# A decoder layer's attention output projection: from two fp32 products to three passes of rounded parts

**Profile.** One profiled execution on the slowest core, in us unless ns is written; L12 is line 12 of the kernel. 1 busy time (PEld: TensorE's weight loads), 2 busy tenths in 40 slices (PEclk: granted clock), 3 DMA queues, 4 the chain that ended last, 5 costly groups with the idle time before them and its releaser, 6 DMA issues.

```text
span 984.7 us, 29858 instructions
## 1 busy us (share of the span) xinstructions
PE 924.1 (94%) x10845; PEld 822.1 (83%) x10845; DVE 663.6 (67%) x1977; ACT 607.5 (62%) x1531; POOL 386.9 (39%) x639
## 2 busy tenths in 40 slices
PE   6899999999999999999888999999999999999950
PEld 4788888888888888888777999999999999999950
DVE  3577877877877778878653677575755775665536
ACT  3556656666566666676665576565755675665536
POOL 0324544554554566555533432222322323232223
PEclk9999999999999999999999999999999999999985
DMA  8111141112111121113012552523435433523228
GB/s 280 51 34 56 56 148 42 59 55 66 51 40 56 56 67 56 56 40 125 24 39 47 123 139 44 139 44 60 124 55 137 94 89 54 130 46 48 43 39 334
DMA packets 57361, 79.90 MB, mean 81 GB/s; under 512 B 5728, under 2 KB 46048, under 8 KB 57120
## 3 DMA queue, kind: packets, MB, share of 16 engines
q1 hardware_dynamic: 41504, 58.50, 18.6%
q0 software_dynamic: 13536, 18.16, 10.9%
q10 hardware_dynamic: 2208, 1.73, 0.6%
HBM read 52.10 MB, written 29.71 MB: 83 GB/s over the span
## 4 chain that ended last, share of the span: by engine, by line
PE 80%; ACT 7%; DVE 6%; issue 4%; DMA 2%; POOL 1%; ACTq 0%; DVEq 0%; SPq 0%; POOLq 0%
PE bank L828 16%; PE bank L511 12%; PE bank L842 11%; PE bank L844 5%; PE bank L647 4%; PE bank L673 4%; PE bank L573 3%; PE bank L694 3%; PE bank L718 3%; PE bank L598 3%; PE bank L626 3%; PE bank L593 2%; ACT h_f L1171 2%; PE bank L732 2%; ACT last_out L1243 1%
## 5 line engine op out<-in xcount | busy, mean ns | idle before, releaser
L828 PE MATMUL bank<-xs_hi,w_both 128*128 128x256 f32 x1152 | 241.0, 286 | 0.6 <-DVE xs_lo L1471 0.5
L1721 POOL DMA_INDIRECT residual_sum<-y_w,meta_i x72 | 119.5, 1660 | 294.1 <-DVE y_w L1543 261.7
L1165 ACT ACTIVATE h_parts<-bank,bfc_s 128x256 fp32r<-128x256 f32 x288 | 140.0, 486 | 153.1 <-PE bank L828 150.4
L1501 DVE TENSOR_TENSOR h_parts<-h_f,h_parts 128x256 fp32r<-128x256 f32 x288 | 121.3, 425 | 138.8 <-ACT h_f L1171 136.2
L842 PE MATMUL bank<-w_both,h_parts 128*128 128x512 f32 x544 | 200.0, 398 | 1.1 <-DVE h_parts L1501 1.1
L828 PEld LDWEIGHTS bank<-xs_hi,w_both 128*128 128x128 f32 x1152 | 190.5, 189 | 8.3 <-issue 1.5
L828 PE MATMUL bank<-xs_lo,w_both 128*128 128x256 f32 x576 | 162.4, 282 | 0.0
L844 PE MATMUL bank<-w_both,h_parts 128*128 128x256 f32 x544 | 153.0, 281 | 0.0
L1171 ACT ACTIVATE h_f<-bank,bfc_s 128x256 f32<-128x256 f32 x288 | 139.4, 484 | 4.0 <-DVE h_parts L1501 3.4
L842 PEld LDWEIGHTS bank<-w_both,h_parts 128*128 128x128 f32 x544 | 102.5, 188 | 20.0 <-DVE h_parts L1501 3.7
L828 PEld LDWEIGHTS bank<-xs_lo,w_both 128*128 128x128 f32 x576 | 109.2, 190 | 0.1
(11 more groups left out here) (186 smaller groups left out, 2144.4 us busy)
## 6 DMA issues: line engine op xcount, KB each, us to landing
rows<-sent_rows SPq DMA_DIRECT2D x37, 258.0 KB
xc_raw<-in_turned SPq DMA_DIRECT2D x32, 256.0 KB, 3.0
w_raw<-in_w_fc SPq DMA_DIRECT2D x8, 1024.0 KB, 5.4
w_raw<-in_w_proj SPq DMA_DIRECT2D x8, 1024.0 KB, 7.8
x_t<-in_x SPq DMA_DIRECT2D x32, 128.0 KB, 2.2
residual_sum<-x_row SPq DMA_DIRECT2D x32, 128.0 KB, 1.7
last_in<-residual_sum SPq DMA_DIRECT2D x7, 512.0 KB, 7.3
result<-last_out SPq DMA_DIRECT2D x7, 512.0 KB, 2.8
```

The costliest lines, as they stand in the source:

```text
L828: last = mm(ps_h(g, j), w[:, at:at + P], v[:, k, :], start=(n == 0), stop=(n == 3 * NCH - 1))
L1165: A(h_hi[j % 4][:, :], ps_h(g, j), ACT.Gelu_apprx_tanh, bias=bias)
L1501: V.tensor_tensor(h_lo[j % 4][:, :], h_f[j % 2][:, :], h_hi[j % 4][:, :].bitcast(f32), ALU.subtract).then_inc(s["h_split"], 1)
L1721: G.indirect_dma_start(total, bass.IndirectOffsetOnAxis(meta_i[:, half:half + 1], 0), y_w[:, half, :], None, compute_op=ALU.add)\
```

**Timings so far.**

| what | value |
|---|---|
| time, median of 3 | 996.85 us (996.49 to 998.21) |
| profiled execution: time / span | 986.8 us / 984.7 us |
| PE busy | 924.1 us, 94% of the span |
| DVE busy | 663.6 us, 67% |
| ACT busy | 607.5 us, 62% |
| POOL busy | 386.9 us, 39% |
| PE's share of the chain that ended last | 80% |
| the projection (L718) on PE | 128 records, from 58.3 to 533.9 us |

**Task.**

```python
x = _layernorm(x + retention(x, ...))
# cross-attention
q, k, v = split(querys, Wq), split(keys, Wk), split(values, Wv)
scores = jnp.einsum('bhqd,bhkd->bhqk', q, k) * scale
weights = jax.nn.softmax(jnp.where(causal[None, None], scores, -jnp.inf), axis=-1)
attn = jnp.einsum('bhqk,bhkd->bhqd', weights, v)
out = attn.transpose(0, 2, 1, 3).reshape(B, T, D)
x = _layernorm(x + (out @ Wo.T + bo))
x = _layernorm(x + experts(x, ...))
```

**Change tried.** The weights `wo` are split once into a rounded and a low part (ScalarE behind step 0, VectorE behind step 1). For each sequence ScalarE's copy of the turned rows now rounds them to f32r, VectorE subtracts that copy from PSUM to make `attT_lo`, between the second and the third of its four decay products, and TensorE makes the projection in six passes, three for each half of the channels. In odd steps the query product `qx` now comes ahead of the projection, as it did in even steps. The load of `wo` has a semaphore of its own.

```diff
--- before.py
+++ after.py
@@ -148,7 +148,8 @@
         wv_hi = ab("wv_hi", [P, 2, NCH, C], f32r)
         wk_hi = ab("wk_hi", [P, NCH, C], f32r)
         wq_s = ab("wq_s", [P, NCH, C])
-        wo_s = ab("wo_s", [P, NCH, C])
+        wo_raw, wo_lo = over("wo", [P, NCH, C])
+        wo_hi = ab("wo_hi", [P, NCH, C], f32r)
         bo_s = ab("bo_s", [P, C])
         rt_s = ab("rt_s", [P, NCH, E])
         kvb = ab("kvb", [P, NCH, P])
@@ -204,7 +205,8 @@
         att_o = ab("att_o", [P, HPT, T])
         rden = ab("rden", [P, HPT, NT])
         att_n = ab("att_n", [P, HPT, NT, HD])
-        attT = ab("attT", [P, NCH, T])
+        attT = ab("attT", [P, NCH, T], f32r)
+        attT_lo = ab("attT_lo", [P, NCH, T], f32r)
         l2st = ab("l2st", [P, 6])
         l2mv = ab("l2mv", [P, 2])
         l2var = ab("l2var", [P, 1])
@@ -269,7 +271,7 @@
             return ps_sum[half][:, 0:C] if two_sums(g) else bank_g[:, half * C:(half + 1) * C]
 
 
-        names = """got_small got_wqk got_wk got_wv got_decay got_mix got_gn got_late consts_expert warm_zeroed kvb_scaled bits_out zeroed cleared_first cleared
+        names = """got_small got_wqk got_wo wo_high wo_split att_low got_wk got_wv got_decay got_mix got_gn got_late consts_expert warm_zeroed kvb_scaled bits_out zeroed cleared_first cleared
             w_high w_split xc_high xc_split got_bias prep_k k_out prep_q q_out prep_v v_out prep_kx kx_out
             ret_scores ret_decayed ret_done y_sums gn_mean gn_moments gn_chain gn_rstd y_back xb_done y_centred
             ln1_chain ln1_var ln1_rstd x1_done x1_bo_done x1_T x1_T_out qx qx_out
@@ -380,7 +382,7 @@
             sp.dma_start(decay[:, :, :], decay_c).then_inc(s["got_decay"], 16)
             load(At(1))
             sp.dma_start(bits_f, bits_c).then_inc(s["got_mix"], 16)
-            sp.dma_start(wo_s[:, :, :], wo_t.rearrange("(k p) n -> p k n", p=P)).then_inc(s["got_late"], 16)
+            sp.dma_start(wo_raw[:, :, :], wo_t.rearrange("(k p) n -> p k n", p=P)).then_inc(s["got_wo"], 16)
             load(At(2))
             load_turned(1, 0)
             load_turned(1, 1)
@@ -620,7 +622,7 @@
             def qx(c):
                 pe.wait_ge(s["x1_T_out"], c.n + 1)
                 if first(c, 1):
-                    pe.wait_ge(s["got_late"], 64)
+                    pe.wait_ge(s["got_late"], 48)
                 for m in range(NCH):
                     for k in range(NCH):
                         last = mm(ps_g[:, m * P:(m + 1) * P], wq_s[:, k, m * P:(m + 1) * P], x1T[:, k, :],
@@ -713,9 +715,11 @@
                 last.then_inc(s["att_back"], 1)
 
             def att_proj(c):
-                pe.wait_ge(s["att_back_out"], c.n + 1)
-                for k in range(NCH):
-                    last = mm(ps_f[:, 0:C], attT[:, k, :], wo_s[:, k, :], start=(k == 0), stop=(k == NCH - 1))
+                pe.wait_ge(s["att_low"], c.n + 1)
+                if first(c, 1):
+                    pe.wait_ge(s["wo_split"], 1)
+                last = three(ps_f[:, 0:C], [p for k in range(NCH) for p in (
+                    (attT[:, k, :], wo_hi[:, k, :]), (attT_lo[:, k, :], wo_hi[:, k, :]), (attT[:, k, :], wo_lo[:, k, :]))])
                 last.then_inc(s["att_proj"], 1)
 
             def x2_turn(c):
@@ -775,8 +779,8 @@
                         pe.sem_inc(s["rows_turned"], EVER)
                         turn_rows(0)
                     run(x1_turn, At(k - 1))
+                    run(qx, At(k - 1))
                     run(att_proj, At(k - 3))
-                    run(qx, At(k - 1))
                     run(att_scores, At(k - 2))
                     run(ret_values, At(k))
                     run(rank, At(k - 4))
@@ -1058,6 +1062,10 @@
                 act.wait_ge(s["att_back"], c.n + 1)
                 A(attT[:, :, :].rearrange("p k t -> p (k t)"), ps_f[:, 0:C], ACT.Copy)\
                     .then_inc(s["att_back_out"], 1)
+
+            def wo_high():
+                act.wait_ge(s["got_wo"], 16)
+                A(wo_hi[:, :, :], wo_raw[:, :, :], ACT.Copy).then_inc(s["wo_high"], 1)
 
             def x2_T_out(c):
                 act.wait_ge(s["x2_T"], c.n + 1)
@@ -1138,6 +1146,7 @@
                         run(max_hi_out, At(k - 1))
                 if k == 0:
                     bits_out()
+                    wo_high()
                 if SPLIT <= k < SPLIT + HC // SPLITS:
                     for j in range(SPLITS):
                         split_hi(0, 0, SPLITS * (k - SPLIT) + j)
@@ -1329,6 +1338,18 @@
                                 rden[:, :, :].unsqueeze(3).to_broadcast([P, HPT, NT, HD]), ALU.mult)\
                     .then_inc(s["att_norm"], 1)
 
+            def wo_low():
+                dve.wait_ge(s["wo_high"], 1)
+                V.tensor_tensor(wo_lo[:, :, :].rearrange("p k n -> p (k n)"), wo_raw[:, :, :].rearrange("p k n -> p (k n)"),
+                                wo_hi[:, :, :].bitcast(f32).rearrange("p k n -> p (k n)"), ALU.subtract)\
+                    .then_inc(s["wo_split"], 1)
+
+            def att_low(c):
+                dve.wait_ge(s["att_back_out"], c.n + 1)
+                V.tensor_tensor(attT_lo[:, :, :].rearrange("p k t -> p (k t)"), ps_f[:, 0:C],
+                                attT[:, :, :].bitcast(f32).rearrange("p k t -> p (k t)"), ALU.subtract)\
+                    .then_inc(s["att_low"], 1)
+
             def ln2_stats(c):
                 dve.wait_ge(s["att_proj"], c.n + 1)
                 dve.wait_ge(s["x1_bo_done"], c.n + 1)
@@ -1398,7 +1419,10 @@
             def step(k):
                 odd = k % 2
                 if not odd:
-                    for r in range(NT):
+                    for r in range(2):
+                        run(ret_decay, At(k), r)
+                    run(att_low, At(k - 3))
+                    for r in range(2, NT):
                         run(ret_decay, At(k), r)
                     pair_run(x_low, (k + 2) // 2, 0)
                     run(ln2_stats, At(k - 3))
@@ -1443,7 +1470,8 @@
                         run(ln1_norm, At(k))
                         run(max_split, At(k - 1))
                         run(pick, At(k - 3))
-
+                if k == 1:
+                    wo_low()
 
             V.memset(gelu_warm[:, :], 0.0)
             V.memset(y_sq[:, :], 0.0).then_inc(s["warm_zeroed"], 1)
@@ -1547,6 +1575,8 @@
 
                 if j == 1:
                     att_norm(At(B - 1))
+                if j == 3:
+                    att_low(At(B - 1))
                 if j == 4:
                     ln2_stats(At(B - 1))
                 if j == 5:
@@ -1578,6 +1608,7 @@
                 hidden_low(0, 0)
                 hidden_low(0, 1)
                 pick(At(B - 4))
+                att_low(At(B - 3))
                 ln2_stats(At(B - 3))
                 put(At(B - 4))
                 ln2_norm(At(B - 3))
@@ -1591,6 +1622,7 @@
                 att_norm(At(B - 2))
                 pick(At(B - 3))
                 hidden_low(0, 4)
+                att_low(At(B - 2))
                 hidden_low(0, 5)
                 ln2_stats(At(B - 2))
                 hidden_low(0, 6)
@@ -1779,7 +1811,7 @@
 
             pool.wait_ge(s["got_gn"], 32)
             pool.wait_ge(s["got_small"], 16)
-            pool.wait_ge(s["got_late"], 64)
+            pool.wait_ge(s["got_late"], 48)
             pool.wait_ge(s["zeroed"], 1)
             pool.wait_ge(s["early_padded"], 16 * EARLY)
             for half in range(HALVES):
```

**Forecast.** The prediction took TensorE's order to bound the attention part: fifteen odd steps at 0.33 us and fourteen even at 0.12 give +6.6, the drain saves 0.5, so about +6 us and 1002.9 us, range 994 to 1007.

**Outcome.** Slower: a run takes 0.9% more time than it did.

The changed kernel takes 1002.67 us (median of 8 runs, 999.08 to 1006.09), the kernel before in the same series 996.47 us. The ratio is 1.009 with an interval of 1.0065 to 1.0114: 9.0 us slower (6.5 to 11.4).

The account below looks back on a forecast made before the run.

Parts of the forecast that it names:

- its sum of +6 us: Whole kernel: odd and even steps together lose 6.6 us, the drain's three projections save 0.5; a slower kernel, chance 0.7.
- TensorE has almost no idle time, so its order shows in full: Attention part: TensorE has almost no idle time, so any change to its order there shows fully in the time.
- Six passes save 0.16 us per sequence, 5.1 us in all: Attention projection: six passes take 0.71 us against 0.87 in fp32, saving 0.16 us in each of 32 sequences.
- Odd steps lose 0.33 us because the query product waits for x1T: Odd steps: query product, now first, idles TensorE 0.48 us for ScalarE's copy; shorter projection returns 0.16; net about 0.33 later.
- no second wait here: Odd steps: the low part ends at 299.68, before the query product ends at 299.84, so the projection needn't wait.
- Even steps lose 0.10 to 0.15 us: Even steps: projection ends 0.05 us later, last decay product 0.42 later, which can hold the scores another 0.1 us.
- The projection's wait: Even steps: the projection waits about 0.2 us for the low part and ends 0.05 us later than before.
- the last three projections: Drain at the end of the attention part: three cheaper projections save 0.5 us.
- The strongest way to the other side: Turn around x1T costs nothing, TensorE's modelled ends hiding slack; only saved passes count: about 992 us; faster given 0.2.

**Why the prediction was right in its direction and wrong in its reasons.**

The prediction named a slower kernel and 1002.9 us, and the median was 1002.67 us. But only part of its reasons were those that the runs show, and its sum of +6 us stands against a ratio of 1.009, 9.0 us.

**The main cause.** VectorE's subtraction for the low part of the attention rows stands ahead of the last decay product of a step, and the end of that product is what TensorE waits for, in both kinds of steps: it frees the PSUM bank that the fourth row tile of the attention scores needs. That subtraction alone, added to the kernel before with TensorE's order, its fp32 projection and all its waits untouched, made 1001.43 us of 992.12 (ratio 1.0094, 1.0058 to 1.0131) and lengthened every odd step from 14.18 to 14.51 us and every even one from 15.85 to 16.18, exactly like the whole change. The subtraction takes 0.41 us and moves the end of the decay products by 0.33 us, from 2.48 to 2.81 us behind their start. No run put the subtraction behind the last decay product, so what that would bring back is not shown.

One relation orders all kernels. From the end of the last decay product to the start of `ret_values`, the retention's product that stands behind the scores on TensorE, it is (timeline of one odd and one even step, us; over steps 5 to 28 the medians are the same to 0.01):

```
kernel                         odd step   even step
before                         1.62       1.61
the change                     1.61       1.62
low part alone                 1.62       1.63
six passes alone               1.62       1.61
passes and order, no low part  1.83       1.62
order alone                    1.99       1.62
```

Where it is 1.61 to 1.63, VectorE sets the step. Only two odd steps leave it, those with the new order and without the low part: there TensorE itself comes too late.

A held row tile also holds what stands behind it. With the subtraction alone, the fourth row tile of the scores was released at 308.46 and began at 308.50, and the next records of the other three row tiles began behind it, at 308.51 to 308.52, though the last of their banks had been free since 307.86. The Trainium skill ("TensorE: Matmul & The Clock Gate", section "Step-by-step: what each phase is for") says that matmuls stay in program order. The traces agree for this wait, but not for the records once they are released: in the kernel before nine records of the scores' next stage begin from 301.12 us on, ahead of a last record of the scores at 301.31. The late tile trails while the other three go on. `ret_values`, whose records take all 128 rows, begins 0.40 to 0.41 us behind the start of the last record of the scores, before as in the kernels with the low part or the order alone.

**"TensorE has almost no idle time, so its order shows in full": wrong.** This was the step on which the rest stood. The profile of the kernel before has TensorE busy for 455.9 of the 460 us from 30 to 490, but part of that is waiting inside a group of overlapping row-tile matmuls. The stretch from the start of the scores to `ret_values` is 1.59 us where nothing holds it and 1.97 us in an odd step of before: 0.38 us hidden per odd step. In the even step read for the prediction it is 317.68 - 315.88 = 1.80, so 0.21 us; over the even steps 6 to 28 the median is 1.73, so 0.14.

**Six passes save 0.16 us per sequence, 5.1 us in all: the size was right, the value zero.** They take 0.71 us against 0.87. With the passes alone, in the old order and without the low part, the kernel took 991.49 us against 992.12 (ratio 0.9998) and its steps kept their length. The time saved stands ahead of the wait for VectorE.

**Odd steps lose 0.33 us because the query product waits for x1T: the right number by a wrong sum.** In odd steps the query product now stands ahead of the projection and waits for x1T, its input. The wait is there, 0.47 us each time. But the order alone, with the fp32 projection, costs 0.37 us a step (997.44 us against 992.12, ratio 1.0046); with the six passes it is 0.22. The prediction left out two things that partly cancel: the query product behind the idle time takes 1.16 us in the chain, 0.27 more, and 0.38 us of the delay falls into time in which TensorE waited anyhow: 0.33 + 0.27 - 0.38 = 0.22. In the changed kernel the two delays run side by side: TensorE's would cost 0.22 and VectorE's 0.33, and the greater counts. The prediction called the low part no second wait here, since the projection has it in time. That is true, and beside the point: it is the decay products behind the low part that come late.

**Even steps lose 0.10 to 0.15 us: mis-sized, they lose 0.33.** The prediction had the last decay product end about 0.4 us later, let only 0.1 of it through to the scores and gave no reason for the rest. The whole delay comes through: in the even steps the low part alone, with no projection waiting for it, already costs 0.33. The projection's wait was mis-sized too. The first pass starts 0.34 us later behind the query product than in the kernel without the low part, and the scores start 0.21 us later than before, where the prediction had 0.05. That costs nothing on top: the low part alone, where no projection waits, and the whole change have even steps of the same 16.18 us.

**The total.** Fifteen odd steps at 0.33 were right in size and fourteen even ones at 0.12 were 0.2 us each too low, which is the 3 us between the forecast +6 and the measured 9.0. The 0.5 us that the last three projections were to save is shown by no run. The medians of the two kernels lie 6.2 us apart, less than the ratio says, so the match of the forecast time with the median is partly luck.

**The strongest way to the other side,** that hidden slack swallows the turn around x1T and the passes bring 992 us, had half a truth: there was slack on TensorE, 0.38 us in an odd step. But slack behind another engine swallows gains just as it swallows losses; with everything but the low part the kernel came to 995.5 us against 992.12 (ratio 1.0019, 0.9996 to 1.0042) and not to a gain.

**What to carry to other kernels.**

Before giving work to an engine with a 67% busy share, find the instructions of it whose end another engine waits for, and compare their end with the first need of it, tile by tile: work put ahead of such an instruction costs what it moves that end by (here 0.33 us for a subtraction of 0.41), though the engine idles elsewhere in the step. In these traces a matmul group of row tiles with one record behind the records of the next stage was a group that had been held; compare its length with a place where nothing holds it before calling TensorE the limit. And when two delays meet at the same wait, the greater counts and not the sum, so undoing either alone brings back less than its price: the low part alone costs 0.33 us in an odd step, and leaving it out of the change brought back 0.11 (14.51 to 14.40).

**What the runs showed of the hardware.**

A short idle time on TensorE costs more than the profile shows as idle. With the order alone changed, the query product waits 0.47 us for x1T and the scores begin 0.73 to 0.74 us later. The records give the parts (medians of the odd steps 5 to 27). The idle time is counted from the end of the last record, but where nothing waits the first record of the query product starts 0.16 us ahead of that end. And the eight records with the start of the next group take 1.00 us behind the wait and 0.89 in an even step without one, as the second starts 0.21 us behind the first and not 0.11. 0.47 + 0.16 + 0.10 is 0.74 before rounding, all at a granted clock of 1.00. The chain of waits shows the last two parts as 1.16 us in place of 0.89. In the same way it shows the six passes as 0.97 us in place of 0.71 in an even step of the change, where from start to start they take 0.91 in place of 0.89: there nearly all of the 0.26 is the lost head start.

The Trainium skill ("TensorE: Matmul & The Clock Gate", section "Step-by-step: what each phase is for") explains that the drain of one matmul is hidden behind the fill of the next and shows only when none follows. The traces fit that, though no run here separates the drain from other start-up costs, and matmul ends are modelled.

Two rows of the kernel with the order alone, the timeline of the query product and of the scores:

```profile
302.87 1.16 PE L626 MATMUL bank<-x1T,wq_s 128*128 128x128 f32 x8 [0.47 <-ACT x1T L1027]
...
304.82 1.15 PE L673 MATMUL bank<-qx_own,kxT 32*128 32x256 f32 x16
```

The sixteen records of the scores, 0.37 us or more each, fit into 1.15 us because the four row tiles overlap. The Trainium skill says the same of tiles in different row groups ("TensorE: Matmul & The Clock Gate", section "Part 3: Packing small matmuls — row/col tiling"). That is why a late tile hides in them: while it waits, records of the others are still running, and the engine counts as busy.
